# Four-step projections, new instruction orders and expert numbers read a tile ahead in a gated cross-attention and expert kernel

## The diff under test

- `Q`, `K`, `V` and `OP` are four items each (`Q`, `Qb`, `Qc`, `Qd`, ...), one for each chunk, in the same bank. The first frees the bank, each waits only for its own chunk's weights and, for `K`, `V` and `OP`, its own chunk of the data; the last one signals. Other items can stand between them.
- The last batch's output projections, which were `OA` and `OB` in the banks of the scores and of the heads, are `OP` items in the `jb` banks too.
- `Y` reads the number of the next tile's expert after its own first three matmuls, where it read its own before its first one. The waits that `OA` had for its banks are now at the first `TO` and the first `Y`.
- A handler for additions on VectorE is there, but no list has one: all stay on GpSimd.
- All lists are new. The loads of the first four expert weights to come (`W0 W1 W6 W2`) stand in `CLOSING`, behind all of the last batch's stacking, and not in `ORDER`.

```diff
@@ THROUGH_JB and the steps
-SAME_BANK = {"NL": "NM", "RS": "RL", "PC": "SA", "PD": "SB"}
+SAME_BANK = {"NL": "NM", "RS": "RL", "PC": "SA", "PD": "SB", "Qb": "Q", "Qc": "Q", "Qd": "Q", "Kb": "K", "Kc": "K", "Kd": "K",
+             "Vb": "V", "Vc": "V", "Vd": "V", "OPb": "OP", "OPc": "OP", "OPd": "OP"}
+STEPS = {f"{k}{p}": (k, i) for k in ("Q", "K", "V", "OP") for i, p in enumerate(("", "b", "c", "d"))}
@@ tensor_program
-            def three(out_ap, a_hi, a_lo, b_hi, b_lo, chunks=range(NF)):
...
+            def three(out_ap, a_hi, a_lo, b_hi, b_lo, k):
+                nc.tensor.matmul(out_ap, a_hi, b_hi, start=(k == 0), stop=False)
+                nc.tensor.matmul(out_ap, a_lo, b_hi, start=False, stop=False)
+                return nc.tensor.matmul(out_ap, a_hi, b_lo, start=False, stop=(k == NF - 1))
...
-                elif kind == "K":
-                    pe.wait_ge(s["c_lo"], NF * (t + 1))
-                    wait(pe, s["w_lo_done"], NF)
-                    jb_free(j)
-                    three(jbs[j][:], lambda k: w_hi[1][:, k, c * P:(c + 1) * P], lambda k: w_lo[1][:, k, c * P:(c + 1) * P],
-                          lambda k: c_hi[:, k, :], lambda k: c_lo[:, k, :]).then_inc(s["k_mm"], 1)
-                    jb_held(j, s["k_lo_done"], g + 1)
...
+                elif what == "K":
+                    if k == 0:
+                        jb_free(j)
+                        jb_held(j, s["k_lo_done"], g + 1)
+                    pe.wait_ge(s["c_lo"], NF * t + k + 1)
+                    wait(pe, s["w_lo_done"], k + 1)
+                    last = three(jbs[j][:], w_hi[1][:, k, c * P:(c + 1) * P], w_lo[1][:, k, c * P:(c + 1) * P],
+                                 c_hi[:, k, :], c_lo[:, k, :], k)
+                    if k == NF - 1:
+                        last.then_inc(s["k_mm"], 1)
...
-                elif kind in ("OA", "OB"):
-                    wait(pe, s["exp_done"], 16 * NG * B)
-                    if n == NT - 1:
-                        wait(pe, s["ou_done"], NG * B)
-                    wait(pe, s["nm_done"], NG * (t + 1) - (1 if kind == "OA" else 0))
-                    last = three(last_op[n][:], lambda k: heads_hi[:, k, n * P:(n + 1) * P],
...
+                elif what == "OP":
+                    if k == 0:
+                        jb_free(j)
+                        jb_held(j, s["x1_done"], NT * t + n + 1)
+                    pe.wait_ge(s["nm_done"], NG * t + k + 1)
+                    wait(pe, s["w_lo_done"], 3 * NF + k + 1)
+                    last = three(jbs[j][:], heads_hi[:, k, n * P:(n + 1) * P], heads_lo[:, k, n * P:(n + 1) * P],
+                                 w_hi[3][:, k, :], w_lo[3][:, k, :], k)
+                    if k == NF - 1:
+                        last.then_inc(s["op_mm"], 1)
...
                 elif kind == "TO":
-                    wait(pe, s["x1_done"], NT * B)
+                    if n == 0:
+                        wait(pe, s["ou_done"], NG * B)
...
                 elif kind == "Y":
-                    wait(pe, s["early_ready"] if n < EARLY else s["plan_ready"], 1)
-                    e = nc.tensor.value_load(expert_of(n), min_val=0, max_val=E - 1)
-                    wait(pe, s["ew_lo"], E)
-                    wait(pe, s["x1_done"], NT * (B - 1) + min(n + 1, NSC))
+                    if n == 0:
+                        pe.wait_ge(s["early_ready"], 1)
+                        expert[0] = nc.tensor.value_load(expert_of(0), min_val=0, max_val=E - 1)
+                        wait(pe, s["exp_done"], 16 * NG * B)
+                        wait(pe, s["ew_lo"], E)
                     pe.wait_ge(s["hi"], n + 1)
                     pe.wait_ge(s["lo"], n + 1)
                     wait(pe, s["y1"], n + 1 - NSC)
+                    e = expert[0]
                     for k in range(NF):
                         for m, (a, w) in enumerate(((xt_hi, e_hi), (xt_lo, e_hi), (xt_hi, e_lo))):
                             last = nc.tensor.matmul(scs[n % NSC][:], a[n % WORK][:, k, :],
...
+                        if k == 0 and n + 1 < TILES:
+                            if n + 1 == EARLY:
+                                pe.wait_ge(s["plan_ready"], 1)
+                            expert[0] = nc.tensor.value_load(expert_of(n + 1), min_val=0, max_val=E - 1)
                     last.then_inc(s["y"], 1)
@@ the lists, where the end of attention and the opening differ most
 CLOSING PE
-        "~OA0 ~OB0 ~OA1 ~OA2 ~OB1 ~OB2 ~OA3 ~RT0 ~RT1 ~OB3 ~RL0 TO0 TO1 ~RT2 ~RT3 TO2 ~RL1 ~RC0 TO3 Y0 TO4 Y1 TO5",
+        "~OP0 ~OPb0 ~OPc0 ~OPd0 ~OP1 ~OPb1 ~OPc1 ~OPd1 ~OP2 ~OPb2 ~OPc2 ~OPd2 ~RT0 ~RT1 TO0 ~OP3 ~RT2 ~RL0 ~OPb3",
+        "~OPc3 ~OPd3 ~RC0 ~RT3 TO1 TO2 ~RL1 TO3 Y0 TO4 Y1 Y2 Y3 TO5 Y4 ~LI0 TO6 Y5 TO7 Y6 TO8 Y7 TO9 Y8 TO10 ~RC1",
 CLOSING SP
-        "W3 ~DR2 ~DR3 ~~RW3 W4 W5 W7 EB ~RW0 ~RW1 ~RW2 ~RW3",
+        "~~RW2 ~DR2 W0 ~~RW3 W1 W6 W2 W3 W4 W5 W7 ~DR3 EB ~RW0 ~RW1 ~RW2 ~RW3",
 ORDER DVE (its part of the last batch's end)
-        "^0M8 ^0M9 ^0M10 ^0M11 2NM ^0M12 2NL ^1Q ^0M13 ^0M14 ^0M15 ^0MT ^1K ~RC1 ~LI1 ^1M0 ^1M1 ^1M2 PA ^1M3 ^1M4",
-        "3SC ^1M5 ^1M6 ^1M7 ^1M8 ^2Q W0 3NM PC 3NL ^2K W1 W6 ^1M9 ^1M10 OP0 LR0 ^1M11 ^1M12 ^1M13 OP1 ^1M14 ^1M15",
+        "^0M6 ^0M7 ^0M8 ^0M9 ^0M10 ^0M11 2NM ^0M12 ^0M13 2NL ^0M14 ^0M15 ^1Q ^0MT ^1K ~RC1 ^1M0 ^1M1 W0 ^1M2 ~LI1",
+        "^1M3 PA 3SC ^1M4 W1 ^1M5 PC ^1M6 ^1M7 ^1M8 3NM ^1M9 ^2Q ^1M10 3NL ^2K W6 W2 OP0 LR0 ^1M11 ^1M12 ^1M13 OP1",
 ORDER POOL (the end of the list)
-        "^C3 1A2 ~OP2 ~OP3 1A3 1A4 1A5 ^LX0 ^LX1 2A0 2A1 ^LX2 ^LX3 2A2 OP0",
+        "~LR0 1A0 ^C0 1A1 ^C1 ^C2 ^C3 1A2 ~OP2 ~OP3 1A3 1A4 1A5 ~LR1 ^LX0 ^LX1 2A0 2A1 ^LX2 ^LX3 2A2 2A3 2A4 2A5",
+        "OP0 OP1 3A0 3A1 3A2 3A3 3A4 3A5 ^0A0 ^0A1 ^0A2 ^0A3 ^0A4 GA0 ^0A5",
```

More of the change, by code:

```diff
@@ L51 @@
     "SP": [
-        "1SQ 1SK ~~RW3 ^DC0 2SQ 2SK ^DC1 ^DC2 ~RW0 ^DC3 ~DR2 ~DR3 ^DX0 ~RW1 3SQ ^DX1 3SK ^DX2 ^DX3 W0 DR0 DR1 W1",
-        "^0SQ W6 W2 ^0SK ~RW2",
+        "~~RW2 1SQ 1SK ^DC0 ~~RW3 2SQ 2SK ^DC1 ^DC2 ~RW0 ~RW1 ^DC3 ~DR2 ~DR3 ^DX0 3SQ ^DX1 3SK ^DX2 ^DX3 DR0 DR1",
+        "^0SQ ^0SK",
     ],
     "PE": [
[9 rows of a table removed]
[11 rows of a table added]
     ],
     "ACT": [
[6 rows of a table removed]
[6 rows of a table added]
     ],
     "DVE": [
[6 rows of a table removed]
[6 rows of a table added]
     ],
     "POOL": [
-        "~2A3 ~2A4 ~2A5 ~~LR1 ~3A0 ~3A1 ~3A2 ~3A3 ~3A4 ~3A5 0A0 0A1 0A2 ~OP1 0A3 0A4 ~LR0 0A5 1A0 ^C0 1A1 ^C1 ^C2",
-        "^C3 1A2 ~OP2 ~OP3 1A3 1A4 1A5 ^LX0 ^LX1 2A0 2A1 ^LX2 ^LX3 2A2 OP0",
+        "~LR0 1A0 ^C0 1A1 ^C1 ^C2 ^C3 1A2 ~OP2 ~OP3 1A3 1A4 1A5 ~LR1 ^LX0 ^LX1 2A0 2A1 ^LX2 ^LX3 2A2 2A3 2A4 2A5",
+        "OP0 OP1 3A0 3A1 3A2 3A3 3A4 3A5 ^0A0 ^0A1 ^0A2 ^0A3 ^0A4 GA0 ^0A5",
     ],
@@ L89 @@
     "SP": [
-        "LW1 ^DC0 LW0 ^DC1 LC ^DC2 ^DC3 ^DX0 ^DX1 ~RW2 LW2 ^DX2 ^DX3 LW3 ^0SK ^0SQ ~RW3",
+        "LW1 ^DC0 ^DC1 ^DC2 LW0 ^DC3 ^DX0 LC LW2 LW3 ^DX1 ^DX2 ^DX3 ^0SK ~RW2 ~RW3 ^0SQ",
     ],
     "PE": [
[3 rows of a table removed]
[5 rows of a table added]
     ],
     "ACT": [
[3 rows of a table removed]
[3 rows of a table added]
     ],
     "DVE": [
[4 rows of a table removed]
[4 rows of a table added]
     ],
     "POOL": [
-        "^C0 ^C1 ^C2 ^C3 ^LX0 ^LX1 ^LX2 ^LX3",
+        "^C0 ^C1 ^C2 ^C3 ^LX0 ^LX1 ^LX2 ^LX3 ^0A0 ^0A1 ^0A2 ^0A3 ^0A4 ^0A5",
     ],
@@ L361, in build @@
         jbs = [ps(f"jb{i}", [P, S]) for i in range(NJB)]
-        last_op = scs + [hb]
         s = {n: sem(n) for n in (
@@ L454, in tensor_program @@
         def tensor_program(pe):
-            def three(out_ap, a_hi, a_lo, b_hi, b_lo, chunks=range(NF)):
[L457 to L462, removed]
+            def three(out_ap, a_hi, a_lo, b_hi, b_lo, k):
+                nc.tensor.matmul(out_ap, a_hi, b_hi, start=(k == 0), stop=False)
+                nc.tensor.matmul(out_ap, a_lo, b_hi, start=False, stop=False)
+                return nc.tensor.matmul(out_ap, a_hi, b_lo, start=False, stop=(k == NF - 1))
+            expert = [None]
             free = dict.fromkeys(range(NJB))
@@ L474, in item @@
                 c = g % NG
+                what, k = STEPS.get(kind, (kind, 0))
                 if kind == "S":
@@ L530, in item @@
                     jb_held(j, s["nm_done"], g + 1)
-                elif kind == "Q":
-                    pe.wait_ge(s["t_lo"], NT * (t + 1))
-                    wait(pe, s["w_lo_done"], 2 * NF)
-                    jb_free(j)
-                    three(jbs[j][:], lambda k: w_hi[0][:, k, c * P:(c + 1) * P], lambda k: w_lo[0][:, k, c * P:(c + 1) * P],
-                          lambda k: xn_hi[:, k, :], lambda k: xn_lo[:, k, :]).then_inc(s["q_mm"], 1)
-                    jb_held(j, s["q_lo_done"], g + 1)
-                elif kind == "K":
-                    pe.wait_ge(s["c_lo"], NF * (t + 1))
-                    wait(pe, s["w_lo_done"], NF)
-                    jb_free(j)
-                    three(jbs[j][:], lambda k: w_hi[1][:, k, c * P:(c + 1) * P], lambda k: w_lo[1][:, k, c * P:(c + 1) * P],
```

(67 more changed lines are left out.)

## What the kernel has to compute

```python
# cross-attention, gated
Q = layernorm(x) @ Wq.T + bq ; K = ctx @ Wk.T + bk ; V = ctx @ Wv.T + bv
attn = softmax(Q K^T / sqrt(32))            # per head
x = x + tanh(g_xattn) * ((attn V) @ Wo.T + bo)
# top-1 experts, gated
xt = layernorm(x).reshape(4096, 512)
probs = softmax(xt @ router_w + router_b)
gate, idx = max(probs), argmax(probs)
y = gate * (xt @ expert_w[idx] + expert_b[idx])
out = x + tanh(g_ffn) * y
```

## Baseline

| | before |
|---|---|
| median of 3 runs | 1208.62 us |
| the profiled execution's own time | 1213.92 us |
| its span | 1212.2 us |
| granted TensorE clock, mean | 0.953 |
| TensorE (PE) busy | 1089.9 us, 90% |
| VectorE (DVE) busy | 746.3 us, 62% |
| GpSimd (POOL) busy | 667.3 us, 55% |
| ScalarE (ACT) busy | 557.2 us, 46% |

### Profiler output for the unedited kernel

One profiled execution on the slowest core, in us unless ns is written; L12 is line 12 of the kernel. 1 busy time (PEld: TensorE's weight loads), 2 busy tenths in 40 slices (PEclk: granted clock), 3 DMA queues, 4 the chain that ended last, 5 costly groups with the idle time before them and its releaser, 6 DMA issues.

```text
span 1212.2 us, 18874 instructions
## 1 busy us (share of the span) xinstructions
PE 1089.9 (90%) x5464; PEld 713.1 (59%) x5464; DVE 746.3 (62%) x1620; ACT 557.2 (46%) x1016; POOL 667.3 (55%) x446
## 2 busy tenths in 40 slices
PE   2797999999989998999999989998999887689995
PEld 1563566556655665567556755675567544567774
DVE  5545546666676657565756575657565646677654
ACT  5144643564356435643564356435643446323341
POOL 3046545764576357635763576447735566554553
PEclk9699999999999999999999999999999987698998
DMA  6223223323332333333333333323332454334441
GB/s 228 67 72 99 75 71 83 109 78 82 90 104 79 85 84 104 81 87 82 106 81 86 80 106 82 94 71 110 79 84 54 99 179 162 119 124 132 143 125 64
DMA packets 70884, 119.38 MB, mean 98 GB/s; under 512 B 17854, under 2 KB 18878, under 8 KB 70656
## 3 DMA queue, kind: packets, MB, share of 16 engines
q1 hardware_dynamic: 62496, 98.96, 29.6%
q0 software_dynamic: 6240, 18.68, 4.9%
q10 hardware_dynamic: 2048, 0.53, 0.2%
HBM read 50.42 MB, written 18.66 MB: 57 GB/s over the span
## 4 chain that ended last, share of the span: by engine, by line
PE 56%; issue 10%; POOL 9%; DVE 8%; ACT 3%; DMA 1%; DVEq 1%; ACTq 0%; SPq 0%; POOLq 0%
PE jb L460 20%; PE jb L500 7%; PE sc L480 7%; PE sc L658 6%; POOL psum_keys L1078 6%; PE hb L490 5%; PE jb L513 2%; PE jb L599 2%; POOL c_lo L1082 2%; ACT probs L678 2%; PE hb L646 1%; DVE xn_lo L863 1%; PE jb L591 1%; PE jb L528 1%; PE jb L521 1%
## 5 line engine op out<-in xcount | busy, mean ns | idle before, releaser
L819 DVE TENSOR_REDUCE maxima<-jb 128x1 f32<-128x512 f32 x512 | 322.7, 681 | 91.2 <-PE jb L500 89.6
L678 ACT ACTIVATE probs<-sc 128x512 f32<-128x512 f32 x512 | 281.3, 605 | 165.5 <-PE sc L480 143.3
L1078 POOL TENSOR_TENSOR psum_keys<-probs 128x1024 f32<-128x1024 f32 x64 | 151.9, 2383 | 324.9 <-ACT probs L678 324.9
L1078 POOL TENSOR_TENSOR psum_keys<-psum_keys,probs 128x1024 f32<-128x1024 f32 x128 | 302.4, 2381 | 12.8 <-ACT probs L678 12.6
L500 PE MATMUL jb<-k_stack,q_stack 96*128 96x512 f32 x512 | 182.4, 432 | 27.0 <-DVE k_lo L849 10.4
L480 PE MATMUL sc<-q_stack,k_stack 98*128 98x512 f32 x512 | 196.0, 439 | 7.9 <-ACT probs L678 5.2
L500 PEld LDWEIGHTS jb<-k_stack,q_stack 96*128 96x128 f32 x512 | 93.5, 195 | 103.4 <-issue 57.3
L480 PEld LDWEIGHTS sc<-q_stack,k_stack 98*128 98x128 f32 x512 | 96.9, 195 | 94.8 <-ACT probs L678 43.6
L490 PE MATMUL hb<-probs,values 128*32 128x512 f32 x1024 | 135.2, 613 | 0.7 <-ACT probs L678 0.6
L845 DVE SCALAR_TENSOR_TENSOR q_lo<-jb,bias,q_hi 128x512 fp32r<-128x512 f32 x32 | 24.0, 751 | 81.0 <-ACT q_hi L703 81.0
L658 PE MATMUL sc<-e_hi,heads_hi 128*128 x156 | 67.2, 431 | 3.1 <-issue 2.7
(11 more groups left out here) (239 smaller groups left out, 1953.2 us busy)
## 6 DMA issues: line engine op xcount, KB each, us to landing
k_stack<-k_hi SPq DMA_DIRECT2D x256, 64.0 KB, 2.0
q_stack<-q_hi SPq DMA_DIRECT2D x256, 64.0 KB, 2.0
stage<-in_x SPq DMA_DIRECT2D x63, 256.0 KB, 2.8
stage<-in_ctx_t SPq DMA_DIRECT2D x32, 256.0 KB, 3.0
k_stack<-k_lo SPq DMA_DIRECT2D x128, 64.0 KB, 2.0
q_stack<-q_lo SPq DMA_DIRECT2D x128, 64.0 KB, 2.0
e_lo<-in_ew SPq DMA_DIRECT2D x8, 1024.0 KB, 9.1
rows<-row SPq DMA_DIRECT2D x30, 257.5 KB, 3.1
```

What stands on the lines that cost most here:

```text
L678: nc.scalar.activation(probs[:, kt % 2, h, :], scs[(16 * g + n) % NSC][:], ACT.Exp, scale=SCALE)\
L819: nc.vector.tensor_reduce(maxima[g % 2][:, n:n + 1], jbs[j][:], AX.X, ALU.max).then_inc(s["mx_done"], 1)
L1078: nc.gpsimd.tensor_tensor(psum_keys[:, two, :], in0, probs[:, kt % 2, two, :], ALU.add)\
```

## Forecast, written ahead of the run

TensorE was taken to bound the batches between first and last, and a chain the end of attention. Gains of 3 + 3 + 3 + 4 = 13 us of 1208.6 gave 1196 us, range 1180 to 1213 us.

## Measured

New time over old: 0.9834, so faster.

The changed kernel takes 1192.63 us (median of 4 runs, 1186.46 to 1194.89), the kernel before 1211.89 us in its 4 runs. The ratio is 0.9834, with a 95% interval of 0.9802 to 0.9866: 1.7% faster, 19 us. The profiled execution took 1192.07 us, its span is 1190.3 us.

The account below looks back on a forecast made before the run.

Parts of the forecast that it names:

- Opening: Start of kernel: three quarters of the first projection move into the 16.5 us wait for the context's fourth low part; 3 us.
- Batches: Between first and last batch: new orders and four-step projections take 0.5 us of TensorE's idle time per batch, six batches; 3 us.
- End of attention: Chain after the batches: routing's second half counted before the last value product, last groups' additions before residual ones; 3 us.
- Expert stage: Expert tiles: with the number read a tile ahead, about ten waiting tiles give back 0.6 us each at best; 4 us.
- The strongest way to the other side: VectorE, held by late expert weights, delays last normalisation and planning some 10 us; batches cost 1 us each; 1221 us.

## Afterwards

### Why the prediction was nearly right in its time, and wrong in where the gain lies

The largest single cause of the faster kernel is the new order of the work in the expert stage, which took 8 us out of it in the traces: kernels with the changed code and the old order there have 143.0 to 144.9 us from the first to the last expert matmul, the changed kernel 135.1. With the read of each tile's expert number moved ahead, 11.1 of the 21.9 us between the two profiled spans fall there (146.2 to 135.1 us). It is not the whole: with the changed code and all lists as before the kernel took 1201.8 us (ratio to the kernel before 0.9924), so the code gives some 9 us and all new lists together some 10. With the old lists only from the last batch on it took 1202.1 us, so the times too have the lists' gain behind that point.

The prediction gave 1196 us, and faster by over 1% as the likeliest; measured were 1192.6 us and 1.7%. Its sum of 13 us was made of four terms. That the time came out so near is in part luck: 8 us that the sum had no term for stand against terms that did not show.

- **Opening, 3 us forecast.** It said that three quarters of the first key projection would move into the wait for the context's fourth low part. They did: three of its four steps run before that part is there. But in the new opening GpSimd has the part ready at 19.9 us and not at 16.4, so the waits fell only from 16.5 to 15.4 us and the projection's last matmul starts at 21.0 us, where it started at 20.4. With the lists as before it starts at 17.3 us with step-wise waits and at 21.3 without, the 4 us that were named; 3.4 of them were left when the first row maxima of the scores were transposed, and 0.8 at the second batch's. The four kernels with the new opening and step-wise projections reach that point of the second batch after 165.4 to 166.7 us, two with the opening and the code of before after 168.7 and 170.1: a gain of the right size, but not by the wait that was named.
- **Batches, 3 us forecast.** Six batch periods became 4.1 us shorter, 720.2 instead of 724.3 us. Two kernels with the changed code and the old lists have 720.0 and 719.8, four with the new lists 714.7 to 722.0. A kernel with the new lists up to the last batch and the old ones behind them took 1202.1 us, as did one with all lists old (1201.8 us): the times show no gain by the front's new order.
- **End of attention, 3 us forecast.** The stretch from the last batch's first row maxima to the first expert matmul has 157.7 us instead of 159.7. Four more kernels that keep the old order there have 155.3, 156.1, 157.7 and 157.8, two more with the new order 155.9 and 156.9. No gain by the new order is shown, and this step failed.
- **Expert stage, 4 us forecast, by the number read a tile ahead.** This is the step that was mis-sized. The read ahead does what was said: the issue time before a tile's first matmul is gone. Taken back in the changed kernel it cost 2.8 us in the trace, and the time stayed at 1192.6 us (ratio 0.9843 against 0.9834). With the lists as before the 2.7 us of issue time went too, but the waits for the tiles' low parts grew from 7.2 to 9.7 us: another wait took the place. The other 8 us come from the order of the stage's work, for which the sum had no term. Four kernels that had the read ahead and the old order there have 143.0, 143.2, 144.9 and 143.4 us; with the read ahead and the new order there are 135.1, 135.3 and 137.3, and without the read ahead 137.9.

How the order does it: in the kernel before, VectorE's routing of the last token tiles waited 2.4 us for GpSimd, whose small piece of it stood behind gathers and scatters. The low part of a later tile stood behind that routing on VectorE, so TensorE waited 3.06 us, and its next tile, tile 9 of 39 counted from 0, ran at a granted clock of 0.54. With that one item four places earlier in the kernel before, the expert stage went from 146.2 to 143.3 us, and the kernel to 1208.3 us (ratio 0.9978, 0.9956 to 0.9999). In the trace all of that gain is clock: TensorE's busy time in the stage fell by 3.4 us, as two tiles (9 and 11) no longer ran at the low level, and its idle time rose by 0.5. How much of it is the item's doing is less sure, since tile 11 ran at the high level also in four kernels that keep the item in its old place. For the whole order, compare the changed code with old and new lists: TensorE's idle time in the stage falls from 10.8 to 5.2 us and its busy time from 132.2 to 129.9. The longest waits that went are that of 3.5 us behind the GpSimd item and one of 1.5 us ahead of tile 28, where the old list has two transposes in a row; all six kernels with the old order have the latter, the changed one does not. But moving the GpSimd item alone did not lower the idle time, and which items bring the whole was not taken apart. Nor do the times settle the size: with the expert stage alone in its old order the kernel took 1195.75 us, ratio 0.9864 (0.9817 to 0.9912) against 0.9834 (0.9802 to 0.9866), where its trace says 8 us. Where the code's 9 us lie is open but for the expert stage (146.2 us with the old code, 143.0 with the new one and the old lists): ahead of it the profiles differ by about their scatter.

The level of the clock has its price in rows: expert matmuls start 0.43 us apart at the low level (1.2 GHz) and 0.233 us at the high one (2.80 us for twelve), so a tile of twelve at the low level costs 2.4 us more. The Trainium skill, page "TensorE: Matmul & The Clock Gate", section "Wait — 56ns, not 53.3ns?", states 426.7 ns for 512 columns at 1.2 GHz, with which the trace agrees, and 215.7 ns at 2.4 GHz, where this trace has 233; the measurement decides here. By the page's two figures such a tile would cost 2.5 us more, an estimate.

The strongest way to the other side had been that VectorE, held by late expert weights, delays the last normalisation by 10 us. It did not happen: the first expert weights were loaded later (981.5 us instead of 966.8), and the first expert matmul still came 10.7 us sooner. The 1221 us given for that way are not laid out: 10 us and six times 1 us added to 1208.6 are 1225, and 1218 with the forecast gains of the opening and the expert stage kept.

What the prediction did not see either is how much the split carries within the new lists. With each projection's steps put together again and the other lists kept, the kernel takes 1242.6 us (where the first step stood) or 1271.7 us (where the last stood): 50 and 79 us more than the changed kernel, though with the old lists whole projections cost about 4 us by the ratios (0.996 against 0.9924, with intervals that overlap). Both runs also gave later items other banks and made each projection wait for all its inputs, and these shares were not measured apart. The split's worth depends on the lists, and can't be read from one of them.

### What to carry to other kernels

When every engine follows a fixed list, look for small items of one engine that stand behind long ones and feed a second engine which in turn feeds the busiest: one such item was worth 2.7 us here, in the trace as the price of tiles at low clock behind waits. When a pause of the busiest engine is removed, look which wait takes its place: with the old lists the read ahead left TensorE's idle time in the stage as it was. Cost a new order stage by stage, from the waits of the busiest engine in that stage, and not only where the busy share is lowest; the end of attention with 17.6 us idle in 60 gave nothing that can be told from the spread of the other kernels, the expert stage, 93% busy, gave 11 us, 8 of them by its order. Kernels that share a stage unchanged are repeats of it: their spread (4.4 us at the end of attention) says which gain of one profile means something. An order tuned for small steps can be far worse than the old one once the steps are joined again.

### What the runs showed of the hardware

One wait can cost TensorE more than its length. Every kernel with the old order in the expert stage had tile 9 at 4.2 to 5.4 us instead of 3.0, behind its wait of 3.1 to 4.2 us, and the one with the single item moved had none. The price is not the same each time: behind a wait of 1.58 us tile 11 ran at the low level in the kernel before (0.57) and at the high one in the five other kernels with the old order, which have the same wait. The kernels with joined projections agree: the mean granted clock was 0.934 to 0.943 and 0.942 to 0.946 in their runs and 0.955 to 0.968 in those of the changed kernel. Two rows of the profiled executions, the changed kernel's mean clock and that of the one with the steps joined at the first place:

```profile
core 0: 1190.3 us, clock 0.956
```

```profile
core 0: 1247.9 us, clock 0.934
```
